# Two attentions: the score products behind the softmax maxima are issued further ahead and two to a unit, and the division by the sums is spread over three units

**Profile.** How to read it: one execution, slowest core, us unless ns; L and a number is a source line. 1 busy time by engine, 2 the same in 40 slices (tenths; PEclk the granted TensorE clock), 3 DMA queues, 4 the chain that set the end, 5 groups by cost and what they waited for, 6 DMA issues and landing times. The chain is left out here.

```text
span 2234.1 us, 36712 instructions
## 1 busy us (share of the span) xinstructions
PE 2021.2 (90%) x11546; PEld 1551.9 (69%) x11576; DVE 1427.6 (64%) x2953; ACT 1128.4 (51%) x1606; POOL 633.4 (28%) x623
## 2 busy tenths in 40 slices
PE   3898888589999996889999979999999999999997
PEld 2454454345445435769888858889998889988887
DVE  8666657265666555676656646667676676776774
ACT  4666676456666662322222234456564465654554
POOL 3465455413133104346777400000010000011001
PEclk9999999699999996899999989999999999999998
DMA  2353435300000007643565779899999899998963
GB/s 98 114 170 125 143 113 177 124 1 29 10 19 0 0 1 204 173 124 111 173 188 154 261 296 419 335 371 373 375 377 357 343 379 374 376 359 347 371 251 121
DMA packets 160113, 465.39 MB, mean 208 GB/s; under 512 B 23779, under 2 KB 94178, under 8 KB 130736
## 3 DMA queue, kind: packets, MB, share of 16 engines
q1 hardware_dynamic: 153040, 457.42, 54.8%
q0 software_dynamic: 7008, 7.18, 1.8%
HBM read 379.12 MB, written 87.56 MB: 209 GB/s over the span
## 5 line engine op out<-in xcount | busy, mean ns | idle before, releaser
L1881 PE MATMUL psum<-k_w,k_basis_h 128*128 128x256 f32 (+1 forms) x3040 | 637.1, 308 | 15.5 <-DVE k_basis_l L1958 15.1
L1881 PEld LDWEIGHTS psum<-k_w,k_basis_h 128*128 128x128 f32 x3040 | 493.9, 192 | 48.6 <-DVE k_basis_l L1958 18.3
L1881 PE MATMUL psum<-k_w,k_basis_l 128*128 128x256 f32 (+1 forms) x1520 | 464.5, 306 | 0.0
L1850 ACT ACTIVATE k_square<-k_a,marks 128x1024 f32<-128x1024 f32 x152 | 173.7, 1143 | 386.1 <-DVE k_a L1977 296.4
L1828 POOL DMA_INDIRECT out<-k_Y,k_token x38 | 69.8, 1836 | 899.5 <-DVE k_Y L2025 810.2
L1881 PEld LDWEIGHTS psum<-k_w,k_basis_l 128*128 128x128 f32 x1520 | 291.6, 192 | 12.3
L1958 DVE SCALAR_TENSOR_TENSOR k_basis_l<-k_square,k_basis_h 128x1024 fp32r<-128x1024 f32 x228 | 279.5, 1226 | 7.8
L800 DVE CUSTOM_DVE_ANT_0 psum<-psum,x_mask_bias 128x512 f32<-128x512 f32 x256 | 176.1, 701 | 124.0 <-PE psum L565 119.2
L1853 ACT ACTIVATE k_square<-k_square 128x1024 f32<-128x1024 f32 x228 | 241.9, 1061 | 7.2
L803 DVE TENSOR_REDUCE s_neg_max<-psum 128x1 f32<-128x512 f32 x256 | 168.4, 683 | 100.1 <-PE psum L565 100.1
L1587 ACT ACTIVATE m_hidden<-psum,m_b 128x512 f32<-128x512 f32 x128 | 88.1, 688 | 280.6 <-PE psum L1529 273.3
(11 more groups left out here) (304 smaller groups left out, 3788.5 us busy)
## 6 DMA issues: line engine op xcount, KB each, us to landing
k_w<-w_split SPq DMA_DIRECT2D x152, 1024.0 KB, 8.3
first_w<-w_split SPq DMA_DIRECT2D x38, 2048.0 KB, 7.9
k_w<-w_split SPq DMA_DIRECT2D x38, 2048.0 KB, 10.5
c_raw<-in_kan_sl_W SPq DMA_DIRECT2D x128, 256.0 KB, 4.2
w_split<-c_high SPq DMA_DIRECT2D x128, 256.0 KB, 2.7
w_split<-c_low SPq DMA_DIRECT2D x128, 256.0 KB, 3.1
listed<-d_blank SPq DMA_DIRECT2D x1, 8712.0 KB, 33.7
first_taken<-listed SPq DMA_DIRECT2D x19, 264.0 KB, 2.7
```

The lines of the kernel that those rows point to most:

```text
L1850: ins = act.activation(s, a1[:], ACT.Tanh, bias=const["grid"][:, u:u + 1])
L1881: ins = pe.matmul(o, x[:, r, q, at], w[:, part, q, :], start=(first and q == 0 and i == 0 and opens), stop=(last and q == 3 and i == 2), s ...
```

**Timings so far.**

- time, median of 3 runs: 2230.17 us (2228.27 to 2231.84)
- profiled execution: 2236.02 us, span 2234.1 us
- mean granted TensorE clock: 0.961
- TensorE matmul busy: 2021.2 us (90%)
- VectorE busy: 1427.6 us (64%)
- ScalarE busy: 1128.4 us (51%)
- GpSimd busy: 633.4 us (28%)
- reductions of the self-attention, L803: 256 x 683 ns
- reductions of the cross-attention, L800: 256 x 701 ns
- score products for them, L565, self-attention: 256 x 471 ns, idle before them 37.4 us

**Task.**

```python
x = x + _L0_attn_ref(_layernorm(x), ...)        # itself z + proj(softmax(q k^T / 4) v) of a second layer norm
x = x + _L0_xattn_ref(_layernorm(x), ctx, ctx, mask, ...)
#   scores = einsum('bhqd,bhkd->bhqk', qh, kh) / 4; scores = where(mask == 0, -1e9, scores)
#   attn = softmax(scores, axis=-1); out = einsum('bhqk,bhkd->bhqd', attn, vh); out @ Wo.T + bo
x = x + _L0_ffn_ref(_layernorm(x), ...)         # 4 MLP and 4 KAN experts, the top 2 for each token
```

**Modification.** The list of three or two products per unit goes. Score product s now stands for query tile `s % 8 // 2` and head `s // 8 * 2 + s % 2`, so that the first eight of a group need only its first pair of heads. In group g, units 0 to 3 make the second half of the products for group g+1, and units 4 to 7 the first half of those for group g+2, two in each unit; only the first group of all makes 16 in its units 0 to 3. Item M moves from unit 7 to unit 5. The four steps of the division are spread over units 2, 3 and 4, with reductions between them. The layer norm of the next batch (group 1) runs in units 0 to 3, two tiles in each in the self-attention, where it was one tile in each of eight. TensorE gets a new wait at unit 4 for ScalarE's copies of the K and Q of the first pair of group g+2; in group 2 this Q is an item at the end of unit 3. The mask's conversion for the next batch begins in unit 1 of group 2 in place of unit 2.

```diff
--- before.py
+++ after.py
@@ -79,7 +79,6 @@
     SRC = 2 if cross else 1
     UNITS = 8
     SCORES = 4 * TT
-    SCORES_IN = (3, 3, 3, 3, 2, 2, 0, 0)
     SPLIT_AT = (1, 2, 3, 7)
     TILES = H * TT
     SPLITS = SRC * KC + 2 * KC
@@ -107,12 +106,12 @@
                 put(at_k, "KD", ahead, GP * group + i)
                 put(at_q, "QD", ahead, GP * group + i, late=(g == 2 and i == 0))
         if not (last and g == HG - 1):
-            put(7, "M", *divmod(g + 1, HG))
+            put(5, "M", *divmod(g + 1, HG))
         if g == 0 and not first:
             if cross:
                 put(2, "MT", 0, TT - 1, late=True)
             put(6, "OUT", -1, 0)
-            put(7, "OUT", -1, 1, late=True)
+            put(7, "OUT", -1, 1)
         if g == 1 and not last:
             if cross:
                 put(1, "T", 1, 0, late=True)
@@ -131,6 +130,25 @@
                 for t in range(TT - 1):
                     put(2 * t + 2, "MT", 1, t, late=True)
         return units
+
+    def scores_in(g, first, last):
+        units = [[] for _ in range(UNITS)]
+        if not (last and g + 1 == HG):
+            begin = 0 if first else SCORES // 2
+            for s in range(begin, SCORES):
+                units[(s - begin) // ((SCORES - begin) // 4)].append((*divmod(g + 1, HG), s))
+        if not (last and g + 2 >= HG):
+            for s in range(SCORES // 2):
+                units[4 + s // 2].append((*divmod(g + 2, HG), s))
+        return units
+
+    def place(g, last, kind, i):
+        flat = [item for early, late in items(g, last=last) for item in early + late]
+        return [item[0] == kind and item[2] == i for item in flat].index(True), len(flat)
+
+    def new_place(g, first, last, kind):
+        flat = [item for early, late in items(g, first, last) for item in early + late]
+        return flat.index((kind, (g + 2) // HG, GP * ((g + 2) % HG)))
 
     prologue = [("T", 0, i) for i in range(SRC * KC)]
     for c in range(KC):
@@ -458,14 +476,8 @@
                                 place_values(0, g)
 
                 def step(b, g, n, first, last):
-                    values = (n[0], n[1] - 3)
+                    values = (n[0], n[1] - count(items(2)) + place(2, False, "V", 1)[0])
                     for u, (early, late) in enumerate(items(g, first, last)):
-                        if cross and not last and g == 2 and 2 <= u < 2 + TT:
-
-                            if u == 2:
-                                pool.wait_ge(mask_in, b * 16 + 32)
-                            pool.wait_ge(max_ready, b * (SCORES * HG) + SCORES * HG - SCORES + 4 * (u - 2) + 4)
-                            convert_mask(b + 1, u - 2)
                         if u == 6 and g == 2 and not last:
                             add_residual(b + 1)
                         if u == 5 and g == 3 and not last:
@@ -482,6 +494,11 @@
                             if item[0] in ("T", "K", "Q"):
                                 low_part(item, b + 1, n)
                             n = next_item(n)
+                        if cross and not last and g == 2 and 1 <= u <= TT:
+                            if u == 1:
+                                pool.wait_ge(mask_in, b * 16 + 32)
+                            pool.wait_ge(max_ready, b * (SCORES * HG) + SCORES * HG - SCORES // 2 + 2 * u)
+                            convert_mask(b + 1, u - 1)
                         if not cross and u in SPLIT_AT:
                             split.cut(pool, b, len(SPLIT_AT) * g + SPLIT_AT.index(u))
 
@@ -559,7 +576,7 @@
 
                 def scores(b, g, s):
 
-                    t, h = s // 4, 4 * g + s % 4
+                    t, h = s % 8 // 2, 4 * g + s // 8 * 2 + s % 2
                     if not (isinstance(b, int) and b == 0 and g == 0 and s < 2):
                         pe.wait_ge(max_ready, b * (SCORES * HG) + SCORES * g + s - 1)
                     pe.matmul(psum[:, S_BANK + s % 2, :], QT[:, h // 2, t * P:(t + 1) * P], KT[:, h, :],
@@ -615,20 +632,32 @@
                     pe.wait_ge(w_low, 4)
 
                 def step(b, g, n, first, last):
-                    ahead, group = divmod(g + 1, HG)
-
-                    after = 0 if g == 1 or first else len(items((g - 1) % HG, last=last)[-1][1])
-                    for back in (1, 2):
-                        wait_read(pe, (n[0], n[1] - after - back))
-                    s = 0
+                    def wait_reads(n, all_of):
+                        for odd in range(2):
+                            same = [i for i in all_of if i % 2 == odd]
+                            if same:
+                                wait_read(pe, (n[0], max(same)))
+
+                    begun = n
+                    if first or g == 1:
+                        for back in (1, 2):
+                            wait_read(pe, (n[0], n[1] - back))
+                    else:
+                        old = (g - 1) % HG
+                        needed = [("M", g)]
+                        if not (last and g == HG - 1):
+                            needed += [("KD", GP * ((g + 1) % HG) + 1), ("QD", GP * ((g + 1) % HG) + 1)]
+                        at, among = zip(*(place(old, last, kind, i) for kind, i in needed))
+                        wait_reads(n, [n[1] - among[0] + i for i in at])
                     for u, (early, late) in enumerate(items(g, first, last)):
-                        due = 0 if last and ahead else SCORES_IN[u]
-
-                        def next_scores():
-                            nonlocal due, s
-                            if due:
+                        due = scores_in(g, first, last)[u]
+                        if u == 4 and due:
+                            wait_reads(begun, [begun[1] + new_place(g, first, last, kind) for kind in ("KD", "QD")])
+
+                        def next_scores(most=1):
+                            for _ in range(min(most, len(due))):
+                                ahead, group, s = due.pop(0)
                                 scores(b + ahead, group, s)
-                                due, s = due - 1, s + 1
 
                         next_scores()
                         scores_transposed(b, g, u, 0)
@@ -641,7 +670,7 @@
                             weighted_values(b - 1 if g == 0 else b, (g - 1) % HG, TT - 1)
                         if u in (3, 5, 7):
                             weighted_values(b, g, u // 2 - 1)
-                        next_scores()
+                        next_scores(SCORES)
                         for item in late:
                             item_products(item, b, n)
                             n = next_item(n)
@@ -791,13 +820,14 @@
                         steps.link(ins)
 
                 def maximum(b, g, s):
-                    bank, out = psum[:, S_BANK + s % 2, :], neg_max[:, g % 2, s // 4, s % 4:s % 4 + 1]
-                    if cross and s % 4 == 0:
-                        dve.wait_ge(mask_ready, b * TT + s // 4 + 1)
+                    bank, out = psum[:, S_BANK + s % 2, :], neg_max[:, g % 2, s % 8 // 2, s // 8 * 2 + s % 2:s // 8 * 2 + s % 2 + 1]
+                    t = s % 8 // 2
+                    if cross and s < SCORES // 2 and s % 2 == 0:
+                        dve.wait_ge(mask_ready, b * TT + t + 1)
                     dve.wait_ge(scores_ready, b * (SCORES * HG) + SCORES * g + s + 1)
                     if cross:
                         dve.sem_inc(const["vector_waited"], 1)
-                        ins = dve.tensor_tensor_reduce(out=bank, in0=bank, in1=mask_bias[:, s // 4, :], scale=-1.0,
+                        ins = dve.tensor_tensor_reduce(out=bank, in0=bank, in1=mask_bias[:, t, :], scale=-1.0,
                                                        scalar=3e38, op0=ALU.add, op1=ALU.min, accum_out=out)
                     else:
                         ins = dve.tensor_reduce(out, bank, AX_X, ALU.max, negate=True)
@@ -853,25 +883,28 @@
                         read_item(item, 0, (0, i))
 
                 def step(b, g, n, first, last):
-                    ahead, group = divmod(g + 1, HG)
-                    s = normed = 0
+                    normed = 0
                     if g == 1 and not last:
                         steps = Count(dve, ln_step, b * NORM_STEPS)
+                    parts = {2: (None, None, 0), 3: (None, 1, None, 2), 4: (3,)} if g % 2 == 0 and not first else {}
                     for u, (early, late) in enumerate(items(g, first, last)):
-                        if u == 3 and g % 2 == 0 and not first:
-                            for part in range(4):
+                        due = scores_in(g, first, last)[u]
+
+                        def next_maximum(most=1):
+                            for _ in range(min(most, len(due))):
+                                ahead, group, s = due.pop(0)
+                                maximum(b + ahead, group, s)
+
+                        for part in parts.get(u, ()):
+                            if part is None:
```

(14 more changed lines are left out.)

**After the run.** New time over old: 0.9855, so faster.

The changed kernel takes 2198.15 us (median of 4 runs, 2194.94 to 2201.38) against 2230.66 us for the kernel before on the same chip (median of 4, 2228.27 to 2231.84). The ratio is 0.9855, 95% interval 0.9843 to 0.9868: 32.5 us, or 1.5%, faster. The profiled execution took 2201.38 us.

What follows compares the result with a forecast made beforehand. No engine is full; TensorE's standing still for other engines bounds the time. Gains of 23, 8, 6 and 7.7 us, together 45, less 9 and 6 us of new waits, give 30 us: 2200 us, range 2180 to 2222 us.

Steps and rivals of the forecast that it cites:

- the engine pair: Both attentions: TensorE stands still for VectorE's maxima, 87.2 us in the self-attention and 72.7 us in the cross-attention, under half counted real.
- The division: Where three products meet the division: two products a unit and spreading it save 23 us in self-attention, 8 us in cross-attention.
- two waits of 1.61 and 1.66 us: Even self-attention group: TensorE stood for reductions queued behind the division work; about 3.3 us a group to be saved.
- even self-attention groups: Self-attention groups with the division: about 3.3 us saved in each of 7, 23 us.
- the other odd groups: Groups other than the even ones: smaller waits there give perhaps 6 us.
- The layer norm: Ending in unit 3, it removes the transposes' wait for it, 7.7 us.
- The new wait at unit 4: TensorE waits for ScalarE's Q copy after unit 3 of group 2: a loss of 1.3 us in 7 batches, 9 us.
- What ScalarE takes back: ScalarE becomes the next engine waited for: a loss of a further 6 us.
- even groups of the cross-attention: Cross-attention, with mask products and nearer TensorE's limit: 1 us saved in each of 8 even groups, 8 us.

**Why the time was right and the reason for it was not.**

**The time.** 2200 us was forecast with 2180 to 2222 us, and 2198.15 us was measured. The direction, the size, and the engine pair (TensorE waiting for VectorE's reductions, with no engine full) held. The sum that led there did not, and that it ended 2 us from the measured time was luck.

**Main cause.** An attention is worked off in groups of four heads, a group in eight units. The gain comes with the new schedule of the score products for the softmax maxima, and what it lives on is their even rate: two in each of eight units, in place of three, three, three, three, two, two and none, none. With the old schedule and both other parts of the change (the division spread, the layer norm earlier) the kernel took 2235.2 us, no faster than the 2230.35 us before and 37 us above the changed kernel. With every part of the change kept, and only the products of each half group bunched as three, three, two and none, it took 2241.8 us in place of 2198.15 us, slower than before the change: the longer lead and the order by pairs brought nothing without the even rate. (The 43.6 us between them are not the price of the old pattern: bunched in this way TensorE also waited 25.5 us for ScalarE's exponentials of the self-attention, against 10.7 us in the changed kernel and 8.4 us before.)

The mechanism, as the traces show it: a product waits for the reduction of the product two before it, and a reduction takes 0.68 us. In the first half of a group TensorE was held to VectorE's pace, and in units 6 and 7 VectorE had no reductions. Moving four of twelve products out of the first half shortened it by 0.7 to 3.1 us in seven of eight kinds of group (11.4 to 8.8 us in group 0 of the cross-attention), while the half that took them in grew by at most 1.5 us. The first group of each attention, which now makes 16 in place of 12 in its first four units and 24 in place of 16 in all, became longer, by 3.7 us in the self-attention and by 4.4 us in the cross-attention; group 2 of the last batch, which makes 8 in place of 16, became shorter by 4.6 and by 4.9 us, so the two ends nearly cancel. The cross-attention, at a granted clock of 1.00 before and after, became 13.8 us shorter. TensorE's idle time there fell by 5.7 us only; the other 8.0 us are listed as busy time of the same matmuls (340.9 to 332.9 us), since the matmul behind a stop is listed longer (0.50 against 0.39 us in an unbroken row) and the next one starts later (0.34 against 0.23 us). The Trainium skill ("Perfetto Trace Analysis", section "Identifying the Most-Contended Engine") holds that matmul busy time is not a good measure of how near TensorE is to its limit; these two traces agree, with 8.0 us less busy time for the same work.

**The division: the step that failed.** The prediction read two waits of 1.61 and 1.66 us, at the place where three products a unit meet the division by the sums, as waits for reductions queued behind the division. It counted 3.3 us in each of 7 even self-attention groups and 1 us in each of 8 of the cross-attention for two products a unit with the division spread, 31 us in all and its largest term. (The change spreads the division in 7 groups of the cross-attention as well, not 8.) The division has no part in the gain. Spread alone on the kernel before, the kernel took 2236.4 us against 2230.35 us (ratio 1.0027, interval 1.0013 to 1.0042), and put back into one unit on the changed kernel it took 2196.05 us, not to be told from the change. Of the two waits, the first (1.61 us) ends before the division starts, behind VectorE's two evacuations of 0.74 us in unit 1, and stayed at 1.62 us. The second (1.66 us) was the weight load's alone: TensorE was busy at that time with eight matmuls with the values, which took 1.94 us at a granted clock of 0.50, and 1.06 to 1.07 us elsewhere. With one transpose of 0.70 us moved ahead of two reductions, the next product's matmul waited 0.46 us behind them.

The places were wrong with it. By the traces the seven even self-attention groups that hold the division became 11.6 us shorter where 23 us were counted, and those of the cross-attention 15.0 us where 8 us were counted, though the spread division brought nothing. Group 1 of the self-attention, where the layer norm moved too, became 12.2 us shorter in all (7.7 us counted for the layer norm), the other odd groups 4.3 us (6 us counted), and the first groups of the two attentions 8.1 us longer, which was in no term.

**The layer norm.** 7.7 us were counted, read from the weight loads' idle time. The matmuls behind those loads waited 5.0 us, and with this move alone the kernel took 2226.2 against 2230.35 us (ratio 0.9985, interval 0.997 to 1.0): 3 to 4 us by the medians, not clear of nothing. The wait is gone from that trace, so the mechanism was right; the size was about half of what was counted. What the move is worth under the new schedule was not measured.

**The new wait at unit 4.** 1.3 us in each of 7 batches, 9 us, were set against the gain for TensorE's new wait on ScalarE's copy of Q at the end of unit 3. The last batch has no next one to copy for, so the wait stands in 6 places and not 7, with 0.75 us in each. The changed kernel's matmuls stood 4.6 us for that copy, by the waits from 60 to 820 us (total us, times, longest us):

```profile
PE psum L582 <- ACT s_QT L719: 2.3, 3, 0.8
PE psum L582 <- ACT x_QT L719: 2.3, 3, 0.8
```

The term existed at half its size.

**What ScalarE takes back.** A further 6 us were expected to go to ScalarE. A cost of the kind exists, and it comes with item M, the step that brings the transposed maxima into the score operands, whose move from unit 7 to unit 5 the prediction did not price: ScalarE copies the transposed maxima in 1.0 us, and in unit 5 of three groups in four this stands in one unit with the 0.6 us copy of Q. With the item back in unit 7 the kernel took 2188.2 us, 10 us less than the change by the medians, and 7.5 us less if each is set against the kernel before as measured beside it. The gap between the first exponentials of units 4 and 5 shrinks with it, in the means of the self-attention's groups 1 and 3, from 3.83 to 2.67 and from 3.39 to 2.23 us; 0.3 to 0.5 us of that is kept at the end of these groups. The traces show 5.2 us in the self-attention, a part of which can be the clock's (granted 0.99 with the change, 1.00 with the item late), and 1.3 us in the cross-attention; the rest of their difference lies where no code differs. That the copy's place beside the copy of Q is what costs was not tried by itself.

So errors of opposite sign cancelled. Too much was counted for the even self-attention groups (23 against 11.6 us), for the layer norm by about 4 us, and for the new wait (9 against 4.6 us); too little for the even groups of the cross-attention (8 against 15.0 us) and for group 1 of the self-attention; nothing for the first groups' 8.1 us and for the move of item M.

**Where the change loses.** Group 1 of the cross-attention became slower in the second and third batch, 23.3 to 25.2 us. At its start in the third VectorE stood for 2.78 us before a reduction with nothing that the profile shows as the reason, and TensorE waited behind it (timeline of the changed kernel):

```profile
662.04 0.70 DVE L830 CUSTOM_DVE_ANT_0 psum<-psum,x_mask_bias 128x512 f32<-128x512 f32 x1 [2.78 <-issue]
...
662.86 0.19 PEld L582 LDWEIGHTS psum<-KT,x_QT 128*128 128x128 f32 x1 [2.63 <-DVE x_neg_max L830]
```

In all, such gaps of VectorE's reductions in the cross-attention are 8.9 us after and 1.2 us before. Group 1 is where the loop over the batches begins its next turn. The two longest, 2.68 and 2.78 us, stand at the start of group 1 in the second and third batch, which are entered by the loop's jump; in the first batch, where the loop is entered without one, there is none, and group 1 became 0.7 us shorter. That fits the jump, but no run tested it, and the cause stays open.

Also open is what the longer lead and the order by pairs are worth by themselves. Even products in all eight units need the lead, since maxima made in units 6 and 7 would come too late for the next group, so the even rate was not measured without it. The lead and the order without the even rate were: that is the bunched kernel, 2241.8 us.

**What to carry to other kernels.**

Where one engine's results pace another through two buffers, look first at how evenly that exchange is laid over the period: here units with three and units with none cost more than any single operation that was moved between them. Do not price a wait by the operation standing next to it; see whether the wait begins before that operation does, and whether the units around it have room to take it. Price a wait from the starts of the matmuls against an unbroken row: the weight loads' idle time says too much (1.66 us of it cost nothing here), and the matmuls' own says too little (8.0 of 13.8 us of the cross-attention's gain were listed as busy time). Compare halves of the repeating period, since a queue held up early is paid for in its later units.

**What had not been expected of the hardware.**

- The mean granted clock was not the same under all schedules: over the self-attention it was 0.97 before, 0.99 with the change, 1.00 with item M late and 0.96 bunched, each in one trace. Over the whole kernel the runs overlap (0.958 to 0.968 in 25 runs of the kernel before, 0.964 to 0.966 in the four of the changed kernel). With the products bunched, the first group's unit 4, in which a matmul waited 3.08 us, showed a granted clock of 0.68 one batch later; in its equal of the changed kernel it was 1.00. So a part of what even products give may be TensorE staying at 2.4 GHz. An estimate of the most it can be: with all of the time at 1.2 GHz counted as half lost, 0.97 of 337.5 us and 0.99 of 316.3 us differ by 7 of the self-attention's 21.2 us, and by none of the cross-attention's 13.8 us.

The two stretches (from and to in us, length; busy time and instructions of PE, PEld, DVE, ACT and POOL; granted clock, DMA share, GB/s), bunched:

```profile
253.20:261.50 8.30, 4.93 (x17) 3.15 (x19) 6.04 (x10) 2.69 (x5) 6.56 (x8) 0.68 0.65 203
```

Changed:

```profile
239.60:244.40 4.80, 3.28 (x20) 1.65 (x18) 3.79 (x6) 2.65 (x5) 3.91 (x4) 1.00 0.75 249
```

The Trainium skill ("Perfetto Trace Analysis", section "Matmul Optimizations") says that the matmul engine scales its power with its use, so that matmuls should run back to back. These two stretches agree with it: 17 matmuls in 8.30 us at 0.68, 20 in 4.80 us at 1.00.

- A copy of 1.0 us by ScalarE, moved by two units of some 2.5 us each, was worth 7 to 10 us, where the four steps of a division moved by one gave nothing clear of noise.
